# Norms and linear attention with tokens on partitions in place of features on partitions

### Which function is being tuned?

```python
# x: (2, 1024, 128)
x = x + _layernorm(attn(_layernorm(x)))          # linear attention
x = x + _layernorm(ffn_stack(_layernorm(x)))     # six layers: local attention and a gated FFN

def _layernorm(x, eps=1e-05):
    m, v = mean(x, -1), var(x, -1)
    return (x - m) / sqrt(v + eps)

def attn(x):                                     # 16 heads of 8
    Q, K = phi(x @ Wq.T + bq), phi(x @ Wk.T + bk)    # phi = elu + 1
    V = x @ Wv.T + bv
    KV, Z = einsum('bhnd,bhne->bhde', K, V), K.sum(axis=2)
    out = einsum('bhnd,bhde->bhne', Q, KV) / (einsum('bhnd,bhd->bhn', Q, Z) + 1e-6)
    return out @ Wo.T + bo
```

### Which lines change?

Tokens lie on partitions in all four norms, and in the output of the attention. Each chunk's mean and variance by row come from the VectorE instructions `bn_stats` and `bn_aggr`, on four tiles of 128 columns; the power is taken chunk by chunk; the normalisation is a `tensor_scalar` with a mean and an inverse deviation per partition. Where features have to lie on partitions (before Q, K and V, before the output projection and before the loop), TensorE transposes the normalised rows and ScalarE copies them out. Denominators are computed once per head, 64 columns per chunk. The bias of the output projection is added on VectorE, from a row that is broadcast to all partitions. The chunks follow each other through the steps in the order that is written out for each engine. The closing transposes first and then normalises and adds by rows, so that the result is stored without a further transpose. The slot loop is not touched.

Long runs of removed lines are left out here; they stand in the kernel above.

```diff
         x_rows = kT[:].rearrange("p a n -> p (a n)")[:, 0:TOK].rearrange("p (c i f) -> p c i f", c=CHUNKS, i=4)
-        centred = Vw[:, 0]
-        normed = rotA[:].rearrange("p a (b n) -> p (a b) n", b=2)
+        normed = rotA[:].rearrange("p a (b i f) -> p (a b) i f", b=2, i=4)
+        normedT = Vw[:, 0]
+        y_rows = Vw[:, 0].rearrange("p c (i f) -> p c i f", i=4)
         phiQ = Vw[:, 1]
...
-        rden = rotB[:].rearrange("p a n -> p (a n)")[:, 0:2 * CH].rearrange("p (b n) -> p b n", b=2)
-        bd = sq[:, 0:4 * P].rearrange("p (b s n) -> p b s n", b=2, s=2)
+        rec = ln_sqr[:].rearrange("p (c n) -> p c n", c=CHUNKS)
+        bd = sq[:, 0:4 * P].rearrange("p (b n) -> p b n", b=2)
...
+        order = [(0, 0), (0, 1), (0, 2), (0, 3), (1, 0), (1, 1), (2, 0), (2, 1), (1, 2), (1, 3), (2, 2), (2, 3)]
+        order += [(3, c) for c in range(CHUNKS)]
+        def nth(k, c):
+            return order.index((k, c)) + 1
...
-            sp.dma_start(bo_c, bo.rearrange("(p a) -> p a", a=1)).then_inc(s_bias, 16)
+            sp.dma_start(bo_row, bo.partition_broadcast(P)).then_inc(s_bias, 16)
...
-            def ln4(k):
-                pool.wait_ge(l4_eps, k + 1)
-                gp.tensor_tensor(l4_r[:], l4_ve[:], minus_half[:], ALU.pow).then_inc(l4_pow, 1)
+            def row_power(k, c):
+                pool.wait_ge(row_eps, nth(k, c))
+                gp.tensor_tensor(row_r[:, TPC * c:TPC * c + TPC], row_ve[:, TPC * c:TPC * c + TPC], minus_half[:, 0:TPC],
+                                 ALU.pow).then_inc(row_pow, 1)
...
             weights_low(0, 0, 0)
             weights_low(0, 0, 1)
+            table(0, 0)
+            row_power(1, 0)
             weights_low(0, 1, 0)
+            row_power(1, 1)
             weights_low(0, 1, 1)
-            ln4(1)
-            for j in range(TPB):
+            row_power(2, 0)
+            table(0, 1)
+            row_power(2, 1)
+            weights_low(0, 2, 0)
+            row_power(1, 2)
+            table(0, 2)
+            row_power(1, 3)
+            weights_low(0, 2, 1)
+            row_power(2, 2)
+            row_power(2, 3)
+            x_low(0)
+            for j in range(3, TPB):
                 table(0, j)
-            weights_low(0, 2, 0)
-            weights_low(0, 2, 1)
-            ln4(2)
-            x_low(0)
             add(0, 0)
             newton_step(0)
             for s in range(SLOTS):
                 slot(s)
-            ln4(3)
+            for c in range(CHUNKS):
+                row_power(3, c)
...
+            def evac_normed(c):
+                act.wait_ge(nT_done, c + 1)
+                ac.activation(normedT[:, c], ps[:, 7, :], ACT.Copy).then_inc(nT_evac, 1)
...
+            def evac_att(c):
+                act.wait_ge(la_attT, c + 1)
+                if c >= 2:
+                    act.wait_ge(la_y, c - 1)
+                ac.activation(attT[:, c % 2], ps[:, 4 + c % 2, :], ACT.Copy).then_inc(la_attT_evac, 1)
+            def evac_x(c):
+                act.wait_ge(x_T, c + 1)
+                act.wait_ge(la_phiq, CHUNKS)
+                b, col = chunk_cols(c)
+                ac.activation(xin[0:64, b, col:col + CH], ps[0:64, 2 + c % 2, :], ACT.Copy)
+                ac.activation(xin[64:P, b, col + 1:col + CH + 1], ps[64:P, 2 + c % 2, :], ACT.Copy).then_inc(xT_evac, 1)
+            act.wait_ge(s_bias, 64)
+            evac_normed(0)
+            evac_normed(1)
+            features(0)
+            evac_normed(2)
+            features(1)
+            evac_normed(3)
+            features(2)
+            features(3)
             weights_high(0, 0)
+            evac_att(0)
             weights_high(0, 1)
-            for c in range(CHUNKS):
-                act.wait_ge(la_y, c + 1)
-                ac.activation(ysb[:, c], ps[:, 4 + c % 2, :], ACT.Identity, bias=bo_c).then_inc(la_ysb, 1)
-            ln4(1)
+            evac_att(1)
             weights_high(0, 2)
-            ln4(2)
+            evac_att(2)
+            evac_att(3)
+            evac_x(0)
             x_high(0)
-            ac.preload_act_table_set("natural_log_exp_and_others")
+            for c in range(1, CHUNKS):
+                evac_x(c)
             for s in range(SLOTS):
                 slot(s)
-            ln4(3)
-            for c in range(CHUNKS):
-                act.wait_ge(fin_T, c + 1)
-                ac.activation(x_rows[:, c], ps[:, c, :].rearrange("p (i f) -> p i f", i=4), ACT.Copy).then_inc(fin_copied, 1)
...
+            def statistics(k, c, src):
+                for i in range(TPC):
+                    ins = ve.bn_stats(row_st[:, i, :], src[:, i])
+                ins.then_inc(row_stats, 1)
+                dve.wait_ge(row_stats, nth(k, c))
+                for i in range(TPC):
+                    ins = ve.bn_aggr(row_mv[:, TPC * c + i, :], row_st[:, i, :])
+                ins.then_inc(row_means, 1)
+                dve.wait_ge(row_means, nth(k, c))
+                ve.tensor_scalar(row_ve[:, TPC * c:TPC * c + TPC], row_mv[:, TPC * c:TPC * c + TPC, 1], LN_EPS, None,
+                                 ALU.add).then_inc(row_eps, 1)
+            def normalise(k, c, dst, src):
+                dve.wait_ge(row_pow, nth(k, c))
+                for i in range(TPC):
+                    j = TPC * c + i
+                    ins = ve.tensor_scalar(dst[:, i], src[:, i], row_mv[:, j, 0:1], row_r[:, j:j + 1], ALU.subtract, ALU.mult)
+                return ins
+            def x_statistics(c):
+                dve.wait_ge(s_x[c], 16)
+                statistics(0, c, x_rows[:, c])
+            def x_normalise(c):
+                normalise(0, c, normed[:, c], x_rows[:, c]).then_inc(row_norm, 1)
+            x_statistics(0)
+            x_statistics(1)
+            x_normalise(0)
             dve.wait_ge(wT_done, 1)
             ve.tensor_copy(wT, ps[:, 3, :].rearrange("p (a n) -> p a n", a=4)).then_inc(wT_copied, 1)
+            x_statistics(2)
+            x_normalise(1)
+            x_statistics(3)
+            x_normalise(2)
+            x_normalise(3)
...
-            eps4(0)
-            for c in range(CHUNKS):
-                norm4(0, c, normed[:, c])
...
             def block_diagonal(b):
                 dve.wait_ge(la_sum, CPB * (b + 1))
...
+                ve.tensor_tensor(bd[:, b, 0:P], ps[:, 6 + b, 0:P], blocks, ALU.mult)
+                ve.tensor_scalar(bd[:, b, P:P + P // LA_HD], blocks[:, ::LA_HD], ps[:, 6 + b, P:P + 1], None,
+                                 ALU.mult).then_inc(la_bd, 1)
+            def inverse_sums(c):
                 dve.wait_ge(la_den, c + 1)
-                if c >= 2:
-                    dve.wait_ge(la_att, c - 1)
-                ve.tensor_scalar(rden[:, c % 2], ps[:, 2 + c % 2, :], LA_EPS, None, ALU.add).then_inc(la_eps, 1)
+                ve.tensor_scalar(rec[:, c, 0:64], ps[:, 2 + c % 2, 0:64], LA_EPS, None, ALU.add).then_inc(la_eps, 1)
                 dve.wait_ge(la_eps, c + 1)
-                ve.reciprocal(rden[:, c % 2], rden[:, c % 2]).then_inc(la_rden, 1)
+                ve.reciprocal(rec[:, c, 0:64], rec[:, c, 0:64]).then_inc(la_rden, 1)
+            def divide(c):
                 dve.wait_ge(la_rden, c + 1)
...
+                dve.wait_ge(la_num, c + 1)
+                ve.tensor_tensor(normed[:, c].rearrange("p i (h d) -> p (i h) d", d=LA_HD),
+                                 ps[:, c % 2, :].rearrange("p (a d) -> p a d", d=LA_HD),
+                                 rec[:, c, 0:64].unsqueeze(2).broadcast_to([P, 64, LA_HD]), ALU.mult).then_inc(la_att, 1)
+            def y_statistics(c):
+                dve.wait_ge(la_y, c + 1)
+                ve.tensor_tensor(y_rows[:, c], ps[:, 6 + c % 2, :].rearrange("p (i f) -> p i f", i=4),
+                                 bo_row.unsqueeze(1).broadcast_to([P, TPC, P]), ALU.add).then_inc(la_ysb, 1)
+                dve.wait_ge(la_ysb, c + 1)
+                statistics(1, c, y_rows[:, c])
+            def x1(c):
+                x1c = x1_chunk(c).rearrange("p (i f) -> p i f", i=4)
+                normalise(1, c, y_rows[:, c], y_rows[:, c]).then_inc(la_z, 1)
+                dve.wait_ge(la_z, c + 1)
+                ve.tensor_tensor(x1c, y_rows[:, c], x_rows[:, c], ALU.add).then_inc(la_x1, 1)
+                dve.wait_ge(la_x1, c + 1)
+                statistics(2, c, x1c)
+            def x1_normalise(c):
+                normalise(2, c, normed[:, c], x1_chunk(c).rearrange("p (i f) -> p i f", i=4)).then_inc(row_norm, 1)
+            qkv(0)
+            qkv(1)
+            qkv(2)
+            block_diagonal(0)
+            qkv(3)
+            inverse_sums(0)
+            divide(0)
+            block_diagonal(1)
+            inverse_sums(1)
+            divide(1)
+            y_statistics(0)
+            y_statistics(1)
+            inverse_sums(2)
+            divide(2)
+            x1(0)
+            x1(1)
+            inverse_sums(3)
+            divide(3)
+            x1_normalise(0)
+            x1_normalise(1)
+            y_statistics(2)
```

(199 more changed lines are left out.)

30 lines of the change are left out of this document (4 added, 26 removed).

### What did one profiled run look like?

One profiled execution on the slowest core, in us unless ns is written; L12 is line 12 of the kernel. 1 busy time (PEld: TensorE's weight loads), 2 busy tenths in 40 slices (PEclk: granted clock), 3 DMA queues, 4 the chain that ended last, 5 costly groups with the idle time before them and its releaser, 6 DMA issues.

```text
span 1834.1 us, 74352 instructions
## 1 busy us (share of the span) xinstructions
PE 1655.8 (90%) x33124; PEld 1306.0 (71%) x33124; DVE 1333.4 (73%) x1586; ACT 1136.5 (62%) x2212; POOL 1062.2 (58%) x917
## 2 busy tenths in 40 slices
PE   7667999999999999989999989999999999999976
PEld 5356777777777777777777777777777777777754
DVE  3547878877777877868777767778778777778732
ACT  3225676766676775766676666776776665775632
POOL 2346666666566666656666565766666656555500
PEclk8769999999999999999999999999999999999987
DMA  3004444344354344354344343444454343343320
GB/s 113 17 29 116 121 109 123 91 111 105 98 132 109 94 112 108 98 124 108 99 106 109 99 116 104 115 100 108 107 131 115 89 111 95 90 111 99 101 59 23
DMA packets 95438, 183.66 MB, mean 100 GB/s; under 512 B 10024, under 2 KB 29440, under 8 KB 95104
## 3 DMA queue, kind: packets, MB, share of 16 engines
q1 hardware_dynamic: 95120, 178.91, 38.5%
HBM read 126.45 MB, written 52.56 MB: 98 GB/s over the span
## 4 chain that ended last, share of the span: by engine, by line
PE 69%; issue 11%; ACT 9%; DVE 6%; POOL 4%; DMA 1%; POOLq 0%; DVEq 0%; SPq 0%; ACTq 0%
PE ps L823 52%; PE ps L826 17%; DVE rotB L689 3%; ACT sq L440 2%; ACT prob L467 2%; ACT gl L520 2%; ACT L515 1%; POOL rotA L348 1%; POOL rotA L329 1%; DMA v_keep<-Vs 1%; ACT L522 1%; DVE nrm L695 1%; DVE gl L758 1%; DVE mn L709 1%; POOL l_r L305 0%
## 5 line engine op out<-in xcount | busy, mean ns | idle before, releaser
L329 POOL TENSOR_TENSOR rotA<-rotA,rotB 128x1024 f32<-128x1024 f32 x192 | 456.3, 2377 | 348.4 <-DVE rotB L689 348.4
L348 POOL TENSOR_TENSOR rotA<-rotA,rinv 128x1024 f32<-128x1024 f32 x192 | 365.3, 1902 | 13.3
L823 PE MATMUL ps<-wqk,x_hl 128*128 128x512 f32 x1152 | 348.4, 439 | 21.3 <-DVE rotB L689 16.0
L685 DVE TENSOR_TENSOR rotA<-ps,rot_tab 128x1024 f32<-128x1024 f32 x192 | 234.5, 1221 | 126.1 <-ACT sq L440 124.7
L440 ACT ACTIVATE sq<-ps 128x1024 f32<-128x1024 f32 x192 | 197.1, 1026 | 192.7 <-PE ps L823 192.4
L695 DVE TENSOR_REDUCE nrm<-sq 128x16 f32<-128x1024 f32 x192 | 233.1, 1214 | 107.1 <-ACT sq L440 107.1
L823 PEld LDWEIGHTS ps<-wqk,x_hl 128*128 128x128 f32 x1152 | 215.1, 196 | 100.7 <-issue 43.4
L456 ACT ACTIVATE qT<-ps 128x512 f32<-128x512 f32 x192 | 114.8, 598 | 218.0 <-PE ps L826 218.0
L826 PE MATMUL ps<-mats,rotA 128*128 128x128 f32 x1552 | 213.0, 281 | 32.2 <-ACT kT L457 19.7
L689 DVE TENSOR_TENSOR rotB<-ps,rot_tab 128x1024 f32<-128x1024 f32 x192 | 232.9, 1213 | 0.0
L826 PEld LDWEIGHTS ps<-mats,rotA 128*128 128x128 f32 x1552 | 177.4, 144 | 65.2 <-issue 25.1
(11 more groups left out here) (124 smaller groups left out, 2307.7 us busy)
## 6 DMA issues: line engine op xcount, KB each, us to landing
Vw<-v_keep SPq DMA_DIRECT2D x192, 512.0 KB, 6.7
v_keep<-Vs SPq DMA_DIRECT2D x96, 512.0 KB, 3.4
rot_tab<-in_c_rot SPq DMA_DIRECT2D x48, 128.0 KB, 6.4
w_raw<-in_c_wqk SPq DMA_DIRECT2D x11, 512.0 KB, 7.4
wo<-in_c_wo SPq DMA_DIRECT2D x6, 512.0 KB, 8.0
w_raw<-in_c_wv SPq DMA_DIRECT2D x5, 512.0 KB, 7.4
w<-in_c_w SPq DMA_DIRECT2D x6, 342.0 KB
kT<-in_L_attn_x SPq DMA_DIRECT2D x4, 256.0 KB, 4.5
```

The lines of the kernel that those rows point to most:

```text
L329: gp.tensor_tensor(rotA[:, h, :], rotA[:, h, :], rotB[:, h, :], ALU.add).then_inc(add_done[h], 1)
L348: gp.tensor_tensor(qk, qk, rinv[:, h, :].unsqueeze(2).broadcast_to([P, HEADS, HD]), ALU.mult).then_inc(scaled[h], 1)
L685: ve.tensor_tensor(rotA[:, h, :].rearrange("p (a h d) -> p a h d", a=2, d=HD), qk, tab[:, 0, :].rearrange("p (a d) -> p a d", a=2).unsquee ...
L823: return te.matmul(o, lhsT, rhs, start=start, stop=stop, **kw)
```

### What were the times without the change?

| what | value |
|---|---|
| median of three runs | 1828.03 us (1827.76 to 1832.68) |
| the profiled execution's own time | 1835.87 us |
| its span in the trace | 1834.1 us |
| mean granted TensorE clock | 0.96 |
| busy: PE, DVE, ACT, POOL | 1655.8, 1333.4, 1136.5, 1062.2 us |
| first matmul of the loop | 112.89 us |
| last value of the loop written by VectorE | begins 1808.88 us, takes 0.76 us |
| reciprocals of the opening | 4, of 3.353 us |

### What was predicted before the run?

The two ends were taken as chains of waiting engines, with VectorE setting the opening's pace and the loop unchanged; gains of 16 + 27 + 8 = 51 us take 1828 to 1777 us, range 1764 to 1792 us.

### Faster or slower?

Run time went down by 2.9%.

The changed kernel took 1775.07 us (median of 4 runs, 1771.8 to 1776.64), the kernel before 1827.89 us beside it (4 runs, 1822.28 to 1832.68). The ratio is 0.971, with a 95% interval of 0.9678 to 0.9741: 53 us less. The profiled execution took 1773.8 us, with a span of 1771.8 us.

The account below looks back on a forecast made before the run.

Parts of the forecast that it names:

- First norm: Opening, up to the first Q: VectorE sets the pace, first Q at about 16 us instead of 32.33, 16 us gained.
- Projections and sums: Opening, from the first Q at 32.33 to 51.57 us: stays at 19 us.
- From there to the loop: Rest of the opening, 61 us before: smaller reciprocals and per-chunk VectorE work gain 26 to 27 us; loop starts near 70 us.
- Closing: End of the program after the loop: 24.4 us before becomes about 16.5 us, 8 us gained.
- the loop should keep its length: Long loop between opening and closing: unchanged in length, so what the two ends lose comes off the end.
- The strongest way to the other side: Loop entered in another engine phase or at lower TensorE clock stretches over 3%: about 1835 us; slower was given 0.02.

### Why was the prediction right?

The forecast was 1777 us in a range of 1764 to 1792 us; 1775.07 us was measured. The total was right partly by luck, as two errors met in it: too much was expected of the opening, and nothing of the loop.

**The main cause.** The kernel is 53 us faster because the opening became 36.2 us shorter (the loop starts at 76.65 instead of 112.89 us), the closing 7.2 us (17.2 instead of 24.4), and the loop about 10 us, without a change in it. The opening got its gain because a norm no longer is a tour over four engines that waits for all four chunks. In the three norms of the old opening VectorE stood idle for 45.2 us, waiting for TensorE at the end of such tours; over the whole opening its idle time went from 64 to 20 us. Now two VectorE instructions per tile give the statistics (0.87 and 0.38 us for four tiles), chunk by chunk. And four reciprocals of 512 columns (3.35 us each) became four of 64 (0.55 us), 11 us less. No run changed the norms without the reciprocals; the split is read from the traces. That VectorE's time goes to the end undiminished is shown for the new opening: with one wide reciprocal per chunk put back (13.4 us of VectorE), the loop started 12.95 us later and the kernel took 1788.0 us.

**First norm: predicted 16 us gained, measured 15.4** (first Q at 16.96 instead of 32.33 us). Statistics, aggregation and addition were put at 1.5 us a chunk and take 1.4; four normalisations were put at 0.8 us and take 1.1. VectorE was expected to start at 5.5 us and to need 10 us; it started at 3.69 and needed 13.3, in part idle, so two errors met here too.

**Projections and sums: predicted unchanged at 19 us, measured 21.8** (16.96 to 38.71 us). The transposes of the third and fourth chunk and their copies on ScalarE now stand between the chunks: VectorE is idle 3.04 us ahead of the third Q and 1.90 us ahead of the fourth.

**From there to the loop: predicted 35 us, measured 37.9** (38.71 to 76.65; 61.3 before). VectorE's work was mis-sized: four 128-column normalisations take 1.1 us where GpSimd has no more beside them than its power of four columns, but in this stretch four took 1.83 us, eight 2.84 us and the last eight 4.57 us, while GpSimd worked on weights and tables of 256 and 512 columns; one operation on 16 columns took 1.02 instead of 0.23 us. The excess can be seen at single operations. These rows are from narrow windows of the changed kernel's timeline, each a single operation:

```profile
48.41 1.27 POOL L323 TENSOR_TENSOR wqk<-wo,wqk 128x512 fp32r<-128x512 f32 x1
48.71 1.06 DVE L651 TENSOR_SCALAR Vw<-Vw,row_mv,row_r 128x128 f32<-128x128 f32 x1
57.11 1.27 POOL L323 TENSOR_TENSOR wv<-PT,wv 128x512 fp32r<-128x512 f32 x1
57.41 1.05 DVE L651 TENSOR_SCALAR rotA<-xmid,row_mv,row_r 128x128 f32<-128x128 f32 x1
```

A normalisation of 128 columns took 0.34 us elsewhere. These two took 1.06 and 1.05 us, and VectorE's next one began at 49.69 and at 58.38 us, when GpSimd's product ended (49.68 and 58.38). The Trainium skill, page "SBUF — State Buffer", section "SBUF: two separate sides", tells of a port pair that VectorE, in some of its modes, and GpSimd share and hold for a whole instruction. These rows agree with it; GpSimd's power of four columns, 1.03 us long, slowed none of the normalisations beside it, which the rule alone does not tell. No run here took GpSimd's work away, so the cause is read from the trace and not tested.

**Closing: predicted 8 us gained, measured 7.2.** A chunk takes 3.4 us on VectorE, 2.9 were expected; four normalisations that read the matmul results take 1.36 us. With the new closing alone, the kernel was 6 us faster (ratio 0.9968, 0.9944 to 0.9991), and the closing 17.2 us long in its trace.

**The step that failed: "the loop should keep its length".** It became about 10 us shorter (the 53 us of the medians less the 43 us of the two ends; 8 us by the median of 19 later runs of the kernel before). In both kernels TensorE stands still, with nothing that the trace shows to wait for, at places in its stream that are multiples of 126.3 matmuls apart, 46 to 48 times for over 0.3 us. Before, this adds up to 58.3 us, after to 44.0. The opening now has 64 matmuls fewer, and the places moved by half a distance against the loop. Two runs show that this is the cause: 60 small matmuls in idle time of TensorE's opening took the changed kernel from 1775 to 1788 us (the loop 10.4 us longer, its waits up to 54.5 us; 2.2 us are the opening's), and 66 of them took the kernel before from 1826.3 to 1816.3 us (the waits down to 43.7 us). In the traces the loop differs by 18.9 us. TensorE's idle time is 10.4 us less: these waits give 14.3 us, and other idle time grew by 4. The other 8.5 us are busy time, 1560.7 against 1552.2 us for the same instructions. The granted clock goes with it: it was 0.978 over the loop before and 0.985 after, which is about 76 and 50 us at the lower of its two levels, and several of its falls came right behind a long wait. How much of this second part follows from the waits was not tested by itself. The rival, that the loop runs otherwise because it is entered otherwise, fell: entered 13 us later with the wide reciprocals, it took 1677.7 us, as in the changed kernel.

The opening fell 6.8 us short (43 expected, 36.2 measured) and the loop gave some 10 us that nobody had put down; each of these errors is larger than that of the sum, 2 us. The strongest way to the other side, a loop stretched by its new entry, did not come; but the worry was aimed at the right part, as the loop does change with what stands ahead of it.

What stays open: why a wait is long at one place and short at another, and what TensorE waits for there. Over the wait and the 2 us ahead of it the DMA engines' busy share was 0.30 on average before and 0.22 after for waits of 1.2 us and more, 0.05 and 0.12 for those below 0.7 us; but some waits of 1.7 to 2.2 us had almost no transfer beside them (0.01 to 0.03).

### What carries over to other kernels?

A chain over several engines that has to collect all chunks before its next step is worth replacing even by more VectorE work, if it lies outside the part that overlaps: read its price from the first and the last row of the stretch, not from busy shares. Price small VectorE operations with what GpSimd does beside them. When a long unrolled loop changes its length by about half a per cent with no change in it, look at TensorE's waits without a releaser, count the matmuls between them, and shift the stream by some dozens of small matmuls in idle time before crediting or blaming the change. Take several runs of each: a single execution of the kernel before lay up to 10 us from its median.

### What did the runs show of the hardware that was not expected?

TensorE paused 46 to 48 times for over 0.3 us in a loop of 1.7 ms, up to 4.05 us before, always at multiples of about 126.3 matmuls with their weight loads. 66 more matmuls of one column, 2 us of TensorE's time in the opening, made a kernel 10 us faster; 60 made another 13 us slower, some 10 of them in the loop.

A pause of 3.46 us was followed by stretches of 4 us at a granted clock of 0.85 and 0.72.

Statistics of four 128-column tiles took 0.87 us and their aggregation 0.38 us on VectorE, from SBUF, and 0.88 us from the matmul results. The power of 4 columns on GpSimd took 1.01 us, of 16 columns 2.90 us.
